# A four-layer graph network on one core: one preparation stage without a table of edge sums, and a dot-product stage that takes its border half first

## The chip, the cores and the metric

The kernel runs on 1 core of one Trainium2 chip. The metric is the device time of one execution in microseconds (us). Before the change it is 8218.03 us, the median of 3 runs (8207.54 to 8227.17).

## The reference, cut to what matters

A graph of 6250 nodes with 64 features and 200000 edges, sorted by destination node, goes through four residual layers, each behind a layer norm and a ReLU:

```
def gat_conv(...):                                   # layer 0, 3 heads of 64
    loop_attr = segment_sum(edge_attr, dst) / max(count, 1)
    src, dst = src + loop, dst + loop                # a loop edge per node
    logits = a_src[src] + a_dst[dst] + a_edge        # then LeakyReLU, softmax over dst
    out = segment_sum(alpha * xs[src], dst)
...
summed = segment_sum(x[src], dst); x = summed / max(count, 1)        # layer 1, three times
...
out = segment_max(relu([x_i, x_j - x_i] @ W1 + b1) @ W2 + b2, dst)   # layer 2
...
a = sum(h[src] * h[dst]); neigh = segment_sum(h[src] * a, dst)       # layer 3
return neigh @ fc_weight.T
```

The loop edge of layer 0 needs, for each node, the mean of the edge term of the logits over the edges that enter it. That mean comes from running sums of the edge terms along the sorted edge list.

## The kernel before, in words

Nodes are padded to 6272, 49 blocks of 128. Edges are padded to 98 rows of 2048 (for scans along the sorted list) or, turned, to columns of 128 edges (tiles). Each stage is a function with one block of code per engine, whose instructions stand in the order in which they are written; engines wait for each other by counting semaphores, and a stage ends when all of its engines have come to the end of their code.

**The head of the program.** `phase_search` (line 273) computes layer norm and ReLU of the input (VectorE to line 440), the table of layer 0 (features and the source logits, line 441 on), three edge logit heads (lines 451 and 453) and the flags of the sorted list (lines 463 to 467). Beside this POOL gathers 50 tiles of destination numbers (line 333) at places that were found by a coarse search, and VectorE compares and counts them (lines 422 and 426), which gives the first edge of each node. Some 40 small operations turn that into positions and rows (lines 471 to 505).

`phase_dest` (line 510) starts after that. POOL scatters the destination logits of the 49 blocks to the first edges of the nodes in the table `filled` (line 564). ScalarE copies the logit heads, TensorE transposes them into rows, VectorE scans them (line 631), exchanges carries between the rows (lines 632 to 639) and scans again with the carries (line 642). These running sums of the edge terms are stored as the table `edge_sums` (line 591) and gathered back at the last edge of each node (line 570, 49 gathers). VectorE then computes keys and cells for the edge matrix (lines 647 to 679; "the key chain" below), waits for the filled table (loaded at line 594), spreads it by scans along the list (line 685), and TensorE's transposes and VectorE's adds bring it into the logits (line 690).

In both stages SyncE issues clears of the edge matrix `adj` in DRAM (line 270), 34 in the first stage and 52 in the second; 16 more are in the attention stage.

**The attention stage** (`phase_gat`, line 693) loops over 196 chunks of 8 tiles. For each, POOL issues 8 gathers of node rows and 4 indirect writes into `adj`; the results of each chunk are stored as rows of 200 floats (line 817 copies a head). `phase_gat_out` (line 988) gathers one such row per node in seven sets and finishes the layer.

**The dot-product stage** (`phase_dot`, line 1770) multiplies a matrix of node products with `adj`, 128 rows at a time, and sums by node. It has 13 chunks of 512 columns in two halves: half 0 with 7 chunks, half 1 with 6, the last of them with the border columns (sums of runs that are cut between partitions). The items of a half are 49 row blocks times its chunks, 343 and 294. For an item TensorE computes scores into PSUM (line 1853), VectorE multiplies them with a piece of `adj` (line 1921) and TensorE adds the product into an accumulator in PSUM (line 1861). After a half ScalarE copies the accumulators into `wide` (line 1905). After the second half `fc` is applied block by block (line 1872), with two products more per block that spread the border sums by a 0/1 matrix `pick` (line 1887, `pick` made at line 1929); VectorE adds the result to `x` (line 1937) and SyncE stores all of it at once (line 1820).

The halves are walked by this list, whose order the three engines share:

```
steps = [(half, i) for half in range(2) for i in range(NB)]
items = [(q, half, i, c) for q, (half, i) in enumerate(steps) for c in order(half)]
```

## Time and profile before

| | us |
|---|---|
| median of 3 runs | 8218.03 (8207.54 to 8227.17) |
| the profiled execution | 8183.02 |
| its span | 8181.2 |
| PE busy | 4432.4 (54%) |
| DVE busy | 4796.6 (59%) |
| ACT busy | 791.9 (10%) |
| POOL busy | 4923.9 (60%) |

PE is TensorE, DVE VectorE, ACT ScalarE, POOL GpSimd; PEld is TensorE's weight load, and SPq and ACTq are the DMA issues of SyncE and ScalarE. The profiled execution is one run of its own; its time is 35 us under the median. A busy share is an average over stages with different limits, so rows are read by stage. In a timeline row the first number is the start in us from the beginning of the span, the second the time that the group of `xN` like instructions takes, and in brackets stands the idle time of the engine ahead of it and what ended it. A matmul of 32-bit data leaves two records per product.

### The profile page before, as it was taken

The numbers are of one execution on the slowest core, as the hardware profiler recorded it, in microseconds if no ns is written. First come the engines' busy times: TensorE is split into PE (matmuls) and PEld (weight loads), VectorE is DVE, ScalarE is ACT, GpSimd is POOL, SyncE is SP. The second block draws the span as 40 slices with busy tenths as digits, with TensorE's granted clock in tenths as the row PEclk, the third lists the DMA queues.
The fourth block names the chain that finished last, engine by engine and source line by source line (L and its number), as shares of the span: only waits on it lengthen the run. The fifth ranks groups of instructions, "written<-read, shape, count | busy, mean of one in ns | idle before, by whom it ended". The sixth has DMA issues, their size and how long they took to land. (4 is left out here: it accounts for less than half of the span.)

```text
span 8181.2 us, 84218 instructions
## 1 busy us (share of the span) xinstructions
PE 4432.4 (54%) x22318; PEld 2820.2 (34%) x22318; DVE 4796.6 (59%) x8983; ACT 791.9 (10%) x2298; POOL 4923.9 (60%) x5013
## 2 busy tenths in 40 slices
PE   2166666666666666332000999734444444436999
PEld 2155454444544454231000544422222222222223
DVE  7699999999999999678930000123333333325555
ACT  1011111111111111010000000011111111100000
POOL 6777777777777777677775000177777777761000
PEclk8555555555555555555555999756666666668999
DMA  9633333333333333300002988433333333333332
GB/s 329 232 97 102 96 97 97 101 97 97 99 100 97 97 100 98 102 8 1 0 0 61 387 315 314 165 97 106 105 105 105 106 104 106 103 84 120 119 118 90
DMA packets 463691, 973.12 MB, mean 119 GB/s; under 512 B 161870, under 2 KB 246854, under 8 KB 443199
## 3 DMA queue, kind: packets, MB, share of 16 engines
q1 hardware_dynamic: 299184, 831.57, 28.1%
q0 software_dynamic: 160848, 118.47, 9.5%
q10 hardware_dynamic: 3496, 21.03, 0.7%
q8 instruction: 87, 1.43, 0.1%
q14 instruction: 76, 0.62, 0.0%
HBM read 597.56 MB, written 373.05 MB: 119 GB/s over the span
## 5 line engine op out<-in xcount | busy, mean ns | idle before, releaser
L754 POOL DMA_INDIRECT ga_rows<-table,all_src x1568 | 1541.1, 983 | 491.7 <-issue 470.0
L125 POOL DMA_INDIRECT adj<-gr_value,gr_cell x1568 | 1530.5, 976 | 492.2 <-issue 481.1
L1263 POOL DMA_INDIRECT em_rows<-table,em_index x1568 | 1479.5, 944 | 486.9 <-issue 454.2
L120 DVE TENSOR_SCALAR_CACHE_REDUCE gr_same<-gr_key,gr_query 128x784 bf16<-128x784 f32 (+31 forms) x1568 | 1186.1, 822 | 1.7 <-issue 1.3
L1348 PE MATMUL li_acc<-li_adj,li_parts 128*64 128x512 f16 (+1 forms) x5733 | 673.9, 372 | 705.8 <-DMA li_adj<-adj 684.5
L1699 DVE TENSOR_TENSOR_SCAN em_run<-em_flags,em_run,em_ps_m 128x512 f32<-128x512 bf16 x196 | 250.8, 1280 | 1336.5 <-PE em_ps_m L1680 1336.5
L1247 PE MATMUL ga_ps_r<-all_ident,ga_scaled 128*128 128x128 f32 x2352 | 583.8, 420 | 765.3 <-DVE ga_run L932 765.3
L1247 PE MATMUL em_ps_r<-all_ident,em_rows 128*128 128x128 f32 x784 | 218.7, 435 | 1118.0 <-DMA em_rows<-table,em_index 1118.0
L932 DVE TENSOR_TENSOR_SCAN ga_run<-ga_keep,ga_entry,ga_ps_r 128x512 f32<-128x512 bf16 x588 | 730.4, 1271 | 69.5 <-DVE ga_entry_d L927 38.1
L1247 PEld LDWEIGHTS ga_ps_r<-all_ident,ga_scaled 128*128 128x128 f32 x2352 | 474.3, 224 | 854.0 <-issue 837.9
L1247 PE MATMUL ga_ps_b<-all_ident,ga_run 128*128 128x128 f32 x2352 | 586.8, 399 | 300.8 <-ACT ga_back L817 300.0
L1348 PEld LDWEIGHTS li_acc<-li_adj,li_parts 128*64 128x64 bf16 x5733 | 344.3, 109 | 1034.0 <-DVE li_parts L1429 706.3
L817 ACT COPY ga_back<-ga_ps_b 128x512 f32<-128x512 f32 x588 | 344.0, 585 | 2559.8 <-PE ga_ps_b L1247 2559.8
L1921 DVE TENSOR_TENSOR dt_prod<-dt_ps_s,dt_adj 128x512 f32<-128x512 f32 (+1 forms) x637 | 403.7, 675 | 304.6 <-PE dt_ps_s L1853 284.6
L1247 PEld LDWEIGHTS ga_ps_b<-all_ident,ga_run 128*128 128x128 f32 x2352 | 420.4, 208 | 454.3 <-issue 375.5
L1226 POOL DMA_INDIRECT filled<-et_at_dst,all_start_row x49 | 47.0, 958 | 834.6 <-DVE et_at_dst L1536 820.0
L1247 PEld LDWEIGHTS em_ps_r<-all_ident,em_rows 128*128 128x128 f32 x784 | 140.3, 217 | 1182.5 <-DMA em_rows<-table,em_index 1182.5
L1442 DVE COPY li_edge<-li_acc 128x128 f32<-128x128 f32 x3 | 0.9, 291 | 657.4 <-PE li_acc L1358 657.4
L1680 PE MATMUL em_ps_m<-em_hidden,em_w 128*128 128x512 f32 x392 | 375.5, 1061 | 3.1 <-ACT em_hidden L1667 3.1
L916 DVE TENSOR_TENSOR ga_scaled<-ga_rows,ga_weight 128x512 f32<-128x512 f32 x588 | 372.9, 689 | 4.8 <-ACT ga_weight L831 4.8
L1861 PE MATMUL dt_acc<-dt_prod,dt_node 128*64 128x512 f32 (+1 forms) x1274 | 366.8, 609 | 2.2 <-ACT dt_wide L1905 2.2
L1853 PE MATMUL dt_ps_s<-dt_chan 64*128 64x512 f32 (+1 forms) x1274 | 360.5, 634 | 0.6 <-ACT dt_chan L1895 0.6
(351 smaller groups left out, 6357.2 us busy)
## 6 DMA issues: line engine op xcount, KB each, us to landing
li_adj<-adj SPq DMA_DIRECT2D x147, 1632.0 KB, 8.9
sums_heads<-ga_back SPq DMA_DIRECT2D x196, 800.0 KB, 3.6
adj<-gr_zero SPq DMA_DIRECT2D x102, 784.0 KB, 4.6
filled<-gr_zero SPq DMA_DIRECT2D x196, 256.0 KB
em_fill<-filled SPq DMA_DIRECT2D x196, 256.0 KB, 3.5
em_flags<-flags SPq DMA_DIRECT2D x392, 128.0 KB, 3.5
sums<-em_back SPq DMA_DIRECT2D x196, 256.0 KB, 2.1
dt_adj<-adj SPq DMA_DIRECT2D x49, 896.0 KB, 4.7
```

The source lines that it names most:

```text
L120: return nc.vector.tensor_scalar(self.same[:, slot, 0:upto], self.key[:, run, 0:upto], self.query[:, run, at], 0.0, ALU.is_equal, ALU.add, ...
L125: return pool.indirect_dma_start(d["adj"], bass.IndirectOffsetOnAxis(self.cell[:, run, e:e + 1], 0), self.value[:, run, e:e + 1], None)
L754: pool.indirect_dma_start(rows[:, b, u * TW:(u + 1) * TW], None, d["table0"], bass.IndirectOffsetOnAxis(m.src[:, c * U + u:c * U + u + 1], ...
L916: nc.vector.tensor_tensor(scaled[:, b % 2, hd, :].rearrange("p (i s w) -> p i s w", i=PER, s=STREAMS), rows[:, b, :].rearrange("p (s i w) ...
L932: nc.vector.tensor_tensor_scan(run[:, b % 2, hd, :], keep[:, b, :], ps_r[:, (b * HEADS + hd) % 2, :], entry[:, b % 2, hd:hd + 1], ALU.mult ...
L1247: last = nc.tensor.transpose(out[:, i * P:(i + 1) * P], rows[:, i * P:(i + 1) * P], ident)
L1263: pool.indirect_dma_start(rows[:, b, slot(u) * D:(slot(u) + 1) * D], None, table, bass.IndirectOffsetOnAxis(index[:, b, u:u + 1], 0)).then ...
L1348: last = nc.tensor.matmul(acc[out, bank, 0:span(k)], parts[:, h, i, :], adj[:, q % ABUFS, k * CHUNK:k * CHUNK + span(k)], start=i == 0 and ...
L1680: nc.tensor.matmul(w.ps_m[:, b % 2, :], w2[:, :], hidden[:, b % 2, :], start=True, stop=True).then_inc(w.message, 1)
L1853: nc.tensor.matmul(ps_s[:, t % SBANKS, 0:n], chan[rows_of, i * P:(i + 1) * P], chan[rows_of, o:o + n], start=True, stop=True).then_inc(pai ...
L1861: nc.tensor.matmul(acc[part * D:(part + 1) * D, bank, 0:width(half, c)], node[:, i, :], prod[:, t % PBUFS, 0:width(half, c)], start=i == 0 ...
L1921: nc.vector.tensor_tensor(prod[:, t % PBUFS, 0:n], ps_s[:, t % SBANKS, 0:n], adj[:, q % DBUFS, c * CHUNK:c * CHUNK + n], ALU.mult).then_in ...
```

## The change

**One preparation stage.** `phase_prep` takes the place of `phase_search` and `phase_dest`, and one border between stages is gone. The table of h is copied behind the three logit heads; flags come ahead of them. The transposes of the heads, the local scans, the carries and the three scans with carries stand ahead of VectorE's wait for the gathered destination tiles. The running sums go back to columns by TensorE transposes, and ScalarE copies them to `edge.sum`; there is no `edge_sums` table, no store and no gather of it. Start positions are computed first of the small operations, and POOL's scatters wait for them alone; the load of the filled table waits for the scatters alone.

```diff
-                act.wait_ge(scattered, 16 * NB)
-                act.wait_ge(cells_ready, 1)
...
-            for b in range(NB):
-                pool.indirect_dma_start(m.edge_sum[:, b, :], None, d["edge_sums"], bass.IndirectOffsetOnAxis(m.end_pos[:, b:b + 1], 0)).then_inc(gathered, 16)
...
-CLEARS = (34, 86, NPAD * WCOL // P // TILES // CLEAR)
+CLEARS = (52, 86, NPAD * WCOL // P // TILES // CLEAR)
...
+            for hd in range(HEADS):
+                act.wait_ge(sums_t, hd + 1)
+                for a in range(A):
+                    nc.scalar.copy(by_row(edge.sum, a, hd), split(ps_w[:, :, 0:ROWP], a)).then_inc(sums_taken, 1)
+            act.wait_ge(scattered, 16 * NB)
+            act.dma_start(fill, d["filled4"][0:ROWS, :].rearrange("(p e) w -> p e w", p=ROWP)).then_inc(fill_in, 16)
```

(The lines on ScalarE and POOL are cut from the two old functions and the new one; in the new stage SyncE issues 52 clears, then the store of the start rows, which waits for them to be computed, then 34 clears.)

**Attention stage.** The row of a chunk's result is 204 floats wide. ScalarE copies the chunk's edge sums into it, and the next stage takes the mean from the gathered row:

```diff
-SW = HEADS * D + 2 * AW
+SW = HEADS * D + 3 * AW
...
+                    nc.scalar.copy(back[:, b, :, HEADS * D + 2 * AW:HEADS * D + 2 * AW + HEADS].rearrange("p (i s) w -> p s i w", s=STREAMS),
+                                   edge.sum[:, bass.ds(c * U, U), :].rearrange("p (s i) w -> p s i w", s=STREAMS))
...
-                link(nc.vector.tensor_tensor(of(mean), m.edge_sum[:, lo:hi, 0:HEADS], bcast(of(m.inv_count), HEADS), ALU.mult))
-                link(nc.vector.tensor_tensor(of(mean), of(mean), bcast(of(m.has), HEADS), ALU.mult))
...
                 dve.wait_ge(gathered[g], 16 * n)
+                link(nc.vector.tensor_tensor(of(mean), sums[:, lo:hi, HEADS * D + 2 * AW:HEADS * D + 2 * AW + HEADS], bcast(of(weight), HEADS), ALU.mult))
+                link(nc.vector.tensor_tensor(of(own), of(own), of(mean), ALU.add))
+                link(nc.vector.scalar_tensor_tensor(falls[2], of(own), SLOPE, of(own), ALU.mult, ALU.max))
```

**Dot-product stage.** Half 1, which holds the border columns and blocks 28 to 48, comes first. Behind it, inside half 0, TensorE makes the border products (`borders`), adds the border sums of blocks 0 to 27 into the accumulators (`spread`, 14 products) and applies `fc` to blocks 28 to 48 in three sets (`FAR_SETS`), which stand in the list of items; VectorE adds each set to `x`, SyncE stores it at the end of its queue. After the last item blocks 0 to 27 are left, in seven sets of four (`NEAR_SETS`), one product per block, the copies to `wide` divided between ScalarE and VectorE, one store per two sets. All of `pick` is made before the first item. SyncE issues the load of the node table first, then the store of the mean; `x` and `fc` are loaded after the first four pieces of `adj`.

```diff
-        steps = [(half, i) for half in range(2) for i in range(NB)]
+        steps = [(half, i) for half in (1, 0) for i in range(NB)]
...
+        turns = {NB + 4 + 2 * g: blocks for g, blocks in enumerate(FAR_SETS)}
...
+            if q in turns:
+                items.append((q, half, i, None, turns[q]))
...
+            sp.dma_start(node[:, 0:NB, :], by_lane(d["table"])).then_inc(node_in, 16)
             sp.dma_start(by_node(d["mean"]), m.x[:, :, :]).then_inc(x_out, 16)
-            sp.dma_start(node[:, 0:NB, :], by_lane(d["table"])).then_inc(node_in, 16)
...
+                if half == 0 and i == 0 and c == 0:
+                    pe.wait_ge(wide_ready, UPS[1])
+                    borders()
...
+                if half == 0 and i == 2 and c == 0:
+                    spread()
...
+            for g, (lo, hi) in enumerate(NEAR_SETS):
+                bank = g % UPS[0]
+                pe.wait_ge(wide_dve if bank % 2 else wide_ready, bank // 2 + 1 + (0 if bank % 2 else UPS[1]))
                 for b in range(lo, hi):
+                    last = turned(near(g)[:, (b - lo) * D:(b - lo + 1) * D], b, lambda part: fc[:, part, :], True)
```

The order of the instructions shows the moves at three places. First POOL in the head of the program, from the gathers of the destination tiles (`se_edges`, `pr_halves` now) to the end of the preparation; `filled` is the table of destination logits, `de_entry` and `pr_entry` the logit with which a row of the list begins. Before:

```order
L333 DMA se_edges<-in_dst_tiles,se_where 128x128 x50
L276 UNCONDITIONAL_BRANCH
L206 ISA
L558 UNCONDITIONAL_BRANCH
L560 IOTA de_pad 128x8
L564 DMA filled<-de_value,all_start_pos 206976x4 x49
L567 DMA de_entry<-node,de_first_dst 98x4
L570 DMA all_edge_sum<-edge_sums,all_end_pos 128x4 x49
L513 UNCONDITIONAL_BRANCH
```

and now:

```order
L367 IOTA all_lane 128x1
L369 IOTA pr_pad 128x8
L373 DMA pr_halves<-in_dst_tiles,pr_where 128x128 x50
L377 DMA pr_entry<-node,pr_first_dst 98x4
L381 DMA filled<-pr_value,all_start_pos 206976x4 x49
L280 UNCONDITIONAL_BRANCH
```

The 49 gathers of edge sums are gone, the one gather of entries stands ahead of the scatters, and the scatters are POOL's last work of the stage.

Second VectorE, around its wait for the gathered tiles. Before, the compare (line 422) follows the flags (lines 466 and 467):

```order
L466 TENSOR_SCALAR se_flags<-se_flags 98x2048
L467 TENSOR_SCALAR se_flags<-se_flags 98x2048
L422 TENSOR_TENSOR se_less<-se_edges,all_node_no 128x6400
L426 TENSOR_REDUCE se_count<-se_less 128x50
L471 SCALAR_TENSOR_TENSOR se_begin<-se_group,se_count 128x50
L472 TENSOR_TENSOR se_degree<-se_begin 128x49
```

and now (the compare is line 520, the scans with carries line 585):

```order
L577 COPY pr_tail_t<-pr_banks 3x98
L578 COPY pr_unbroken_t<-pr_banks 3x98
L579 SCALAR_TENSOR_TENSOR pr_carry_t<-pr_unbroken_t,pr_tail_t 3x98
L581 COPY pr_carry<-pr_banks 98x3
L585 SCALAR_TENSOR_TENSOR pr_attr<-pr_keep,pr_carry,pr_halves 98x2048 x3
L520 TENSOR_TENSOR pr_halves<-pr_halves,all_node_no 128x6400
L524 TENSOR_REDUCE pr_count<-pr_halves 128x50
L591 SCALAR_TENSOR_TENSOR pr_begin<-pr_group,pr_count 128x50
```

The carries and scans that stood in the second stage now stand ahead of the compare.

Third TensorE at the end of the program. Before, each block takes one product with `fc` (line 1872) and two with `pick` (line 1887) after the last item:

```order
L1872 MATMUL dt_ps_s<-dt_fc,dt_wide 128x64
L1887 MATMUL dt_ps_s<-dt_border,dt_pick 128x64 x2
L1872 MATMUL dt_ps_s<-dt_fc,dt_wide 128x64
L1887 MATMUL dt_ps_s<-dt_border,dt_pick 128x64 x2
L1773 UNCONDITIONAL_BRANCH
```

and now:

```order
L1872 MATMUL dt_ps_s<-dt_chan 128x512 x2
L1907 MATMUL dt_acc<-dt_prod,dt_node 64x512 x4
L1856 MATMUL dt_ps_s<-dt_fc,dt_wide 128x64 x16
L1856 MATMUL dt_acc<-dt_fc,dt_wide 128x64 x12
L1764 UNCONDITIONAL_BRANCH
```

with the products of `pick` inside the second half, the first of them in one piece:

```order
L1891 MATMUL dt_acc<-dt_pick,dt_border 64x512 x14
L1907 MATMUL dt_acc<-dt_prod,dt_node 64x512 x2
L1872 MATMUL dt_ps_s<-dt_chan 128x512 x2
```

After the last item (lines 1872 and 1907 are its scores and its add) 28 small products are left, where before there were 49 times three.

## Rows read from the trace of the kernel before

**Rows 1.** Busy time, attention stage: window, PE, PEld, DVE, ACT, POOL, clock, DMA, GB/s.

```profile
330.00:3300.00 2970.00, 1848.88 (x8783) 1459.16 (x8784) 2720.93 (x5294) 425.58 (x1336) 2262.46 (x2311) 0.55 0.35 102
```

**Rows 2.** Timeline, ends of two stages: start, us, engine, line, operation, count, idle, releaser.

```profile
145.08 1.00 POOL L564 DMA_INDIRECT filled<-de_value,all_start_pos  x1 [0.73 <-DVE de_value L624]
...
237.27 1.52 POOL L564 DMA_INDIRECT filled<-de_value,all_start_pos  x1 [0.30 <-issue]
...
259.74 0.34 ACTq L594 DMA_DIRECT2D de_scratch<-filled  x1
...
276.30 13.52 DVE L685 TENSOR_TENSOR_SCAN de_spread<-de_keep,de_entry,de_scratch 98x2048 f32<-98x2048 bf16 x3 [16.66 <-DMA de_scratch<-filled]
...
301.83 2.95 DVE L690 TENSOR_TENSOR gat_logit<-gat_logit,de_ps_w 128x392 f32<-128x392 f32 x4 [3.03 <-PE de_ps_w L617]
...
318.34 0.94 POOL L570 DMA_INDIRECT all_edge_sum<-edge_sums,all_end_pos  x1 [0.30 <-issue]
...
329.98 1.27 DVE L892 COPY ga_pick<-all_ident 6x64 f32<-6x64 f32 x6 [25.20 <-PEq L207]
```

**Rows 3.** Timeline of the product stage: start, switch of halves, end.

```profile
7421.19 0.33 SPq L1806 DMA_DIRECT2D mean<-all_x  x1
...
7435.27 13.80 PE L1843 MATMUL dt_ps_s<-all_ident,dt_node 128*64 128x128 f32 x204 [112.48 <-DMA dt_node<-table]
...
7458.43 1.93 PE L1861 MATMUL dt_acc<-dt_prod,dt_node 128*64 128x512 f32 x4
...
7829.59 1.97 PE L1861 MATMUL dt_acc<-dt_prod,dt_node 128*64 128x512 f32 x2 [2.18 <-ACT dt_wide L1905]
...
8134.64 1.07 ACT L1905 COPY dt_wide<-dt_acc 128x512 f32<-128x512 f32 x2 [305.10 <-PE dt_acc L1861]
...
8170.70 0.39 SPq L1820 DMA_DIRECT2D out<-dt_x  x1
```

**Rows 4.** Busy time by engine, last products and what follows them.

```profile
8000.00:8134.00 134.00, 134.00 (x519) 32.42 (x516) 80.71 (x131) 0.00 (x0) 0.00 (x0) 1.00 0.33 104
8134.00:8171.00 37.00, 34.28 (x300) 33.43 (x298) 13.16 (x21) 1.87 (x5) 0.00 (x0) 1.00 0.00 1
```

**Rows 5.** Timeline of VectorE, ScalarE and POOL inside the first two stages.

```profile
114.70 0.94 POOL L333 DMA_INDIRECT se_edges<-in_dst_tiles,se_where  x1 [0.30 <-issue]
...
119.05 6.82 DVE L422 TENSOR_TENSOR se_less<-se_edges,all_node_no 128x6400 f32<-128x6400 int32 x1 [12.95 <-DMA se_edges<-in_dst_tiles,se_where]
...
144.31 0.22 DVE L623 MEMSET de_value<- 128x196 f32 x1 [1.58 <-PEq L207]
...
149.32 3.12 ACT L587 COPY de_logit<-gat_logit 128x392 f32<-128x392 f32 x4 [60.54 <-issue]
...
182.53 0.16 DVE L639 COPY de_carry<-de_ps_z 98x3 f32<-98x3 f32 x1 [0.58 <-PE de_ps_z L611]
...
186.43 13.24 DVE L642 TENSOR_TENSOR_SCAN de_sums<-de_keep,de_carry,de_logit_r 98x2048 f32<-98x2048 bf16 x3
...
199.59 0.14 DVE L647 CAST all_run_end<-de_before 128x2 f32<-128x2 int32 x1
```

**Rows 6.** Busy time by engine, four stretches of the first stage.

```profile
51.43:58.87 7.44, 2.36 (x11) 1.78 (x11) 7.11 (x7) 1.01 (x2) 5.61 (x7) 1.00 0.98 359
58.87:67.49 8.62, 8.62 (x39) 7.18 (x38) 8.44 (x5) 1.88 (x4) 7.40 (x5) 1.00 0.92 336
100.25:106.12 5.87, 0.00 (x0) 0.00 (x0) 5.80 (x4) 0.00 (x0) 4.96 (x4) 1.00 1.00 348
132.74:142.75 10.01, 0.00 (x0) 0.00 (x0) 8.59 (x41) 0.00 (x0) 0.00 (x0) 1.00 0.18 67
```

**Rows 7.** Timeline of POOL, one scatter beside a scan.

```profile
176.09 4.56 POOL L564 DMA_INDIRECT filled<-de_value,all_start_pos  x1 [0.30 <-issue]
```

**Rows 8.** Timeline of SyncE's queue, the clears of the edge matrix.

```profile
25.20 106.04 SPq L270 DMA_DIRECT2D adj<-gr_zero  x34
...
145.08 145.72 SPq L270 DMA_DIRECT2D adj<-gr_zero  x52
```

More of the change, by code:

```diff
@@ L689, in _ @@
                 for a in range(A):
-                    nc.vector.tensor_tensor(by_row(a, hd), by_row(a, hd), split(ps_w[:, :, 0:ROWP], a), ALU.add).then_inc(joined, 1)
+                    nc.vector.tensor_tensor(by_row(edge.logit, a, hd), by_row(edge.logit, a, hd), split(ps_w[:, :, 0:ROWP], a), ALU.add).then_inc(joined, 1)
 def phase_gat(nc, m, d, edge, g):
@@ L1855, in add, with spread @@
+            def spread():
+                pe.wait_ge(pick_ready, 1)
+                for u in range(UPS[0]):
+                    for r in range(RUNS):
+                        for c in (u, u + UPS[0]):
+                            if c < CHUNKS_IN[0]:
+                                part = c // UPS[0]
+                                nc.tensor.matmul(acc[part * D:(part + 1) * D, u, :], border[:, 0, r, :], pick[:, r, c * CHUNK:(c + 1) * CHUNK], start=False, stop=False)
             def add(t):
-                q, half, i, c = items[t]
+                q, half, i, c, blocks = items[t]
+                if blocks:
+                    pe.sem_inc(added, 1)
+                    return
@@ L1896, in _ @@
             act.wait_ge(wide_clear, 1)
[L1897 to L1905 removed]
+            act.wait_ge(added, ends[NB - 1])
```

553 lines of the change are left out of this document (281 added, 272 removed).

## The prediction, made before the change was run

> **What bounds the kernel now.** I read the busy time by stage first. From 330 to 3300 us, the attention stage, POOL has 2311 instructions in 2970 us, one each 1.29 us, and nothing else is near its limit but VectorE (2721 busy); ScalarE has 426 us of work there [rows 1]. So that stage, and the one after it, run at the pace of indirect transfers. The change adds ScalarE work to the first and takes one VectorE operation per set from the other, so neither should move. What the change can move is the head of the program and its tail.
>
> The head is read from the timeline. The program's first two stages end with POOL: VectorE's last add of the destination term ends at 301.83 + 2.95 = 304.78, but POOL's last gather of edge sums ends at 319.28, and the attention stage's first instruction stands at 329.98, 10.7 us later [rows 2]. At the end of the first stage, where POOL had been done since 115.64, the next stage's first instruction waited only 1.58 us [rows 5]. I therefore read the 10.7 us as the price of a POOL transfer that finishes last.
>
> The tail is read from the product stage. It starts at 7421.19, TensorE gets its node table at 7435.27, and from there to 8134 it works without a gap: 134 of 134 us, clock 1.00, 519 records at four a product, 1.03 us per product or 0.52 for each of its two matmuls [rows 3, 4]. After the last product come 37 us with TensorE busy in small products (300 records, two each: 150 products in 34.28 us, 0.229 us apiece), and one store from 8170.70 to the end at 8181.2 [rows 3, 4]. From 8134.64 to the end is 46.6 us.
>
> **The head, step by step.** I follow the path that will set the end.
>
> 1. VectorE, from 51.43. The table copy and weight folds (7.44), three logit heads (3 x 8.62) and the flags (5.87) stand in another order, but all are still there [rows 6]: 51.43 + 7.44 + 25.86 + 5.87 = 90.6. ScalarE's copies of the logits stand behind its table and node stores, so they start at about 92.4 (an estimate, 1.8 for three short copies and two DMA issues; between 91 and 95).
> 2. Logit copies, transposes, three local scans and the carry: 149.32 to 182.69, 33.4 us [rows 5]. Carry at 125.8. Then three scans of 13.24 us end at 139.1.
> 3. These 47 us formerly stood behind the search; now they stand before VectorE's wait on the 50 gathers of edge tiles. Those were issued to 115.64 and landed at 119.05 [rows 5], with VectorE idle in the end. Now scans run beside them, and an indirect issue under a scan took 4.56 instead of 0.94 us [rows 7]. Were all six scans to catch one: 119.05 + 6 x 3.62 = 140.8. So the tiles arrive between 119 and 141, at the worst 1.7 us after the scans. I take 139.1.
> 4. Compare and count: 119.05 to 132.74, 13.7 us [rows 5, 6]. Of the 41 small operations that follow, 10.01 us or 0.244 each [rows 6], seven now come before the scatters: 139.1 + 13.7 + 1.7 = 154.5. In the old kernel the first scatter was at 145.08 [rows 2]; it starts 9 us later.
> 5. VectorE goes on: 34 small operations (8.3), to 162.8, then the key chain, 199.59 to 259.74, 60 us [rows 5, 2]: to 222.9.
> 6. POOL has the 49 scatters. In the 8.3 us it issues 6 at 1.25. Under the key chain one takes 1.52 + 0.30 = 1.82 us [rows 2], so 33 go in 60 us, and ten are left: 222.9 + 12.5 = 235.4. Bounds: all at 1.25, 215.8; all at 1.82, 243.7. I take 235.4 because the rows beside this very chain show 1.82. The landing costs 115.64 to 119.05, 3.4.
> 7. The load of the filled table, 16.6 us, from 259.74 to 276.30, then scans, transposes and adds, 28.5 us, to 304.78 [rows 2]. Both stay. In the old kernel they waited for the key chain, now for the scatters: 238.8 + 16.6 + 28.5 = 283.9. POOL is long idle by then, so 1.6 us more: **285.5 against 329.98, -44 us**.
>
> What is removed: the store of the edge sums and 49 POOL gathers, whose end was the stage's. In their place stand 48 TensorE transposes and 12 ScalarE copies; they run beside the key chain, where both engines idle, so I cost them at nothing. If that cover were gone they would cost as much as the logit copies, about 30 us.
>
> What else must be over by then: SyncE's 86 clears of the edge matrix. 34 took 106.04 us (3.12 each) and 52 took 145.72 (2.80) [rows 8]. Now 52 come first: 25.2 + 52 x 3.12 = 187, the store of the start rows (ready at about 158) goes out without a pause, and 34 x 2.80 more end at 283; a small load behind them needs some 2 us. So **the clears end within a few us of the other chain**. DMA moves 336 to 359 GB/s beside the first run of them and is at a share of 0.18 in the pause between the two [rows 6]; that pause, 131 to 145, is gone, and a 3 MB store as well, so they may end near 270. I take the chain of step 7.
>
> On step 6 the Trainium skill speaks against me: its page "SBUF — State Buffer", section "Who interferes with whom", says that GpSimd's descriptor writing is locked out only by VectorE operations in a two-port mode, and that tensor_tensor was not seen to stall such transfers. By it the scatters would go at 1.25 and the sum would be some 11 us better. The trace disagrees: 1.52 us beside tensor_tensor operations and 4.56 beside a scan, against 0.94 alone.
>
> **Attention stage.** One ScalarE copy per chunk, 196 in all, and rows of 816 instead of 800 bytes. ScalarE is busy 14% there [rows 1] and a chunk takes 12 POOL issues, 15.4 us: nothing, with bounds of 0 and the slower rival below.
>
> **The product stage.** Removed: the tail of 46.6 us. In its place: the wide copies, split over two engines (0.9; two took 1.07 [rows 3]), 28 small products (28 x 0.229 = 6.4), one add (under 0.9), and the store of the last four blocks. The old store of 6250 rows took 10.5 us; 512 rows are 0.9 of that by size, and I take 3.0, near the lower bound because a fixed part remains. Sum 11.2: **-35.4**.
>
> Added beside the products, on a TensorE that has no gap, so it counts in full: 21 far blocks x 3 products x 0.229 = 14.4; the spreading of the border sums, 14 products of 512 columns, 12 at 0.52 and two that share a half of the array and so run one after the other at 0.97 (1.93 for two such [rows 3]), 8.2; four border products, 0.9; the pause at the switch of halves, where one add already took 1.97 us at half the clock [rows 3], and the breaks at the far sets, 1.5 (0 to 4). **+25.0**. The product count stays 637. The 14 picks on VectorE move ahead of the first product, which TensorE's transposes of the node table cover (13.80 us [rows 3]).
>
> SyncE now issues the node load ahead of the mean store, both of the same size (6272 nodes of 64 floats); TensorE waited 14 us for the two [rows 3]. Half would be 7; nothing is the other end, if the two still share the queue. I take **-4**. Product stage: -35.4 + 25.0 - 4 = **-14.4**.
>
> **Sum**: -44 - 14 = -58 us. The profiled execution took 8183.02 (span 8181.2) and would take 8125; it lies 35 us under the median of 8218.03, which I lower by the same 58: **8160**.
>
> **Rivals.** A measurement here tells about 0.2% (16.4 us) from no change.
>
> - The 10.7 us stay, because the stage's drain costs that for another reason: head -35, total -49, 8169. For it: I have only two such joints in this trace. Chance 0.10.
> - The clears become the end: at 3.12 throughout, 25.2 + 86 x 3.12 = 293.5, and 4 more for the load behind and the start: head -32, total -46, 8172. For it: they now meet the loads that formerly had the pause. Chance 0.10.
> - They cost 3.5 each, and the head gains nothing (25.2 + 86 x 3.5 = 326): total -14, 8204, no measurable change. Against: neither run of clears was over 3.12. Chance 0.06.
> - Scatters undisturbed, at 1.25 beside VectorE: they end at 215.8, but then the clears, not before about 270, set the end: head -55, total -69, 8149. Against: 1.82 in the same place [rows 2]. Chance 0.06. (It is what the Trainium skill's "SBUF — State Buffer" would make of step 6.)
> - TensorE's clock falls at the new breaks and the 25 us of added work run at half speed: +25, total -33, 8185. For it: the add at 1.97. Against: 1.00 in the old tail's small products [rows 4]. Chance 0.06.
> - **Slower.** The new ScalarE copy stands between the copies of the heads and of the top logits; if it lengthens the attention chunk's pace, 196 chunks pay. Break-even is 58 / 196 = 0.30 us a chunk. At 0.4 it is +78, 8238. Against: ScalarE idles 86%. Chance 0.04.
>
> My forecast has 0.58. Range 8130 to 8192: it holds the forecast and the rivals from 8149 to 8185, with 12 us below 8142 for a clear queue near 270 together with a cheap last store, and leaves out the last two. Faster by over 0.2%: 0.58 + 0.10 + 0.10 + 0.06 + 0.06 = 0.90. Within 0.2%: 0.06. Slower: 0.04.
>
> **What would show it.** First attention instruction near 286, with the last scatter near 235 and POOL idle before the stage's end; a fill load at about 239; SyncE's last clear between 270 and 285. If the last scatter ends near 216, step 6 is wrong; if VectorE waits at the compare past 141, step 3. In the product stage, TensorE's start at 10 instead of 14 us into the stage, 14 products of 512 columns and three far sets inside the second half at clock 1.00, and some 11 us from the last product to the end. The attention stage's chunk pace must stay at 15.4 us; if it rises, the prediction falls.

## The result, and the profile after

| | before | after |
|---|---|---|
| median (executions) | 8212.78 (4) | 8130.23 (4) |
| lowest to highest | 8207.47 to 8227.17 | 8125.86 to 8134.27 |
| ratio | | 0.9897, 95% interval [0.9881, 0.9912] |
| profiled execution | 8183.02 | 8129.13 |
| its span | 8181.2 | 8127.2 |

The change gains 82.6 us at the median, where 58 were forecast; 8130.23 lies at the lower edge of the range. From profile to profile it gains 53.9, 4 less than forecast. Both differences have to be explained, and they have different causes.

The kernel before has executions of two lengths, and its profiled one is of the shorter kind. In this study it was timed 82 times: 13 executions took 8177.8 to 8187.8 us, 69 took 8205.7 to 8227.2, and none lay between.

The profiled spans split in three. To the attention stage's first instruction: 329.98 before [rows 2], 289.89 after, -40.1. From there to the product stage's first instruction: 7091.2 (7421.19 - 329.98) and 7096.3 (7386.19 - 289.89), +5.1. The product stage: 760.0 and 741.0, -19.0. The sum is -54.0.

First the head, in the timeline of the changed kernel (start, us, engine, line, operation, count, idle and releaser), SyncE's clears among it:

```profile
29.74 152.08 SPq L273 DMA_DIRECT2D adj<-gr_zero  x52
...
95.69 3.11 ACT L420 COPY gr_key<-gat_logit 128x392 f32<-128x392 f32 x4 [8.08 <-DVE pr_value L567]
...
128.90 0.16 DVE L581 COPY pr_carry<-pr_banks 98x3 f32<-98x3 f32 x1 [0.58 <-PE pr_banks L478]
...
129.10 13.52 DVE L585 TENSOR_TENSOR_SCAN pr_attr<-pr_keep,pr_carry,pr_halves 98x2048 f32<-98x2048 bf16 x3
...
142.65 6.83 DVE L520 TENSOR_TENSOR pr_halves<-pr_halves,all_node_no 128x6400 f32<-128x6400 int32 x1
...
159.24 1.01 POOL L381 DMA_INDIRECT filled<-pr_value,all_start_pos  x1 [20.37 <-issue]
...
180.54 1.52 POOL L381 DMA_INDIRECT filled<-pr_value,all_start_pos  x1 [0.30 <-issue]
...
183.70 88.87 SPq L273 DMA_DIRECT2D adj<-gr_zero  x34
...
239.05 0.96 POOL L381 DMA_INDIRECT filled<-pr_value,all_start_pos  x1 [0.30 <-issue]
...
242.80 0.32 ACTq L435 DMA_DIRECT2D pr_halves<-filled  x1
...
260.31 13.53 DVE L674 TENSOR_TENSOR_SCAN pr_attr<-pr_keep,pr_entry,pr_halves 98x2048 f32<-98x2048 bf16 x3 [33.77 <-DMA pr_halves<-filled]
...
285.83 2.95 DVE L679 TENSOR_TENSOR gat_logit<-gat_logit,pr_banks 128x392 f32<-128x392 f32 x4 [3.03 <-PE pr_banks L483]
...
289.89 1.27 DVE L883 COPY ga_pick<-all_ident 6x64 f32<-6x64 f32 x6 [1.11 <-PEq L210]
```

Against [rows 2] and [rows 5]: the carry and the scans with carries (L581, L585) now stand ahead of the compare (L520), the scatters (L381) run from 159.24 to 240.01, the fill load is issued at 242.80 in place of 259.74, and no gather of edge sums stands at the end. The last add of the destination term ends at 288.78 and the next stage's first copy comes 1.11 us later, where [rows 2] had 25.20 us of idle VectorE.

Next the busy time by engine: the attention stage, three places inside the products (the switch of halves, the spreading of border sums, a set of far blocks), and the end.

```profile
290.00:3260.00 2970.00, 1847.93 (x8773) 1456.37 (x8773) 2718.07 (x5290) 433.97 (x1521) 2262.91 (x2310) 0.56 0.33 102
...
7714.00:7722.00 8.00, 7.27 (x34) 2.46 (x32) 3.70 (x8) 1.97 (x5) 0.00 (x0) 1.00 0.34 117
...
7734.50:7741.60 7.10, 7.10 (x33) 2.51 (x32) 1.29 (x2) 0.00 (x0) 0.00 (x0) 1.00 0.14 58
...
7760.80:7766.50 5.70, 5.70 (x51) 5.61 (x52) 0.69 (x1) 0.00 (x0) 0.00 (x0) 1.00 0.50 161
...
8116.00:8124.00 8.00, 6.74 (x57) 6.33 (x56) 4.23 (x9) 1.07 (x2) 0.00 (x0) 1.00 0.28 69
```

POOL has 2310 instructions in 2970 us beside 2311 in [rows 1]; ScalarE's work grew by 8 us. The spreading fills 7.10 of 7.10 us (the last of its 14 products run among the adds that follow), a far set of eight blocks 5.70 of 5.70, all at clock 1.00. At the switch TensorE is idle for 0.73 us. In the stretch at the end, which begins with the last product's copies to `wide`, it is busy for 6.74 of 8 us, still at 1.00.

Last the ends of the product stage in the timeline, to be held against [rows 3]:

```profile
7386.19 0.78 SPq L1809 DMA_DIRECT2D dt_node<-table  x1
...
7396.52 14.27 PE L1849 MATMUL dt_ps_s<-all_ident,dt_node 128*64 128x128 f32 x204 [110.53 <-DMA dt_node<-table]
...
8116.31 1.07 ACT L1929 COPY dt_wide<-dt_acc 128x512 f32<-128x512 f32 x2 [396.66 <-PE dt_acc L1907]
...
8116.95 3.79 PE L1856 MATMUL dt_ps_s<-dt_fc,dt_wide 128*128 128x64 f32 x32 [0.68 <-ACT dt_wide L1929]
```

TensorE starts 10.33 us into the stage (14.08 before), and from the copies to `wide` to the end are 10.9 us (46.6 before).

### The profile page after: what moved, and what is told of

It is laid out like the page before. It is cut to its first block and busy times, and to the rows that moved or that the text cites. A ratio compares the mean times of both kernels' runs of the same rounds, so it can differ in the third digit from the quotient of the medians.

```text
span 8127.2 us, 84495 instructions
## 1 busy us (share of the span) xinstructions
PE 4435.8 (55%) x22286; PEld 2817.0 (35%) x22286; DVE 4793.8 (59%) x8986; ACT 809.7 (10%) x2504; POOL 4873.2 (60%) x4964
## 5 line engine op out<-in xcount | busy, mean ns | idle before, releaser
L1970 DVE TENSOR_TENSOR dt_prod<-dt_ps_s,dt_adj 128x512 f32<-128x512 f32 x637 | 403.7, 675 | 298.0 <-PE dt_ps_s L1872 232.4
L1907 PE MATMUL dt_acc<-dt_prod,dt_node 128*64 128x512 f32 x1274 | 366.2, 608 | 0.0
L1872 PE MATMUL dt_ps_s<-dt_chan 64*128 64x512 f32 x1274 | 360.7, 633 | 0.6 <-ACT dt_chan L1936 0.6
```

Of the source, the lines that this page charges most:

```text
L1872: nc.tensor.matmul(ps_s[:, t % SBANKS, 0:n], chan[rows_of, i * P:(i + 1) * P], chan[rows_of, o:o + n], start=True, stop=True).then_inc(pai ...
L1907: nc.tensor.matmul(acc[part * D:(part + 1) * D, bank, 0:width(half, c)], node[:, i, :], prod[:, t % PBUFS, 0:width(half, c)], start=i == 0 ...
L1970: nc.vector.tensor_tensor(prod[:, t % PBUFS, 0:n], ps_s[:, t % SBANKS, 0:n], adj[:, q % DBUFS, c * CHUNK:c * CHUNK + n], ALU.mult).then_in ...
```

## The experiments

Every kernel below was timed beside the kernel before, on the same chip. An execution of the longer kind is called long.

**Two reruns and two halves.** The kernel before again, the changed kernel again, the new preparation alone and the new product stage alone. For the preparation alone `phase_dot` of the kernel before is put back whole:

```diff
-        steps = [(half, i) for half in (1, 0) for i in range(NB)]
+        steps = [(half, i) for half in range(2) for i in range(NB)]
...
-            for g, (lo, hi) in enumerate(NEAR_SETS):
+            for g, (lo, hi) in enumerate(SETS):
```

and for the product stage alone the kernel before gets the new `phase_dot` with its three lists of sets.

> The kernel before, unchanged, timed against itself. Its profiled execution took 8183 us, its other executions 8207 to 8227, while the changed kernel's profiled execution (8129) lies among its other executions (8126 to 8134). Theory A (chance: the old kernel has executions of both lengths, and the profiled one was a short one): times spread from about 8183 to 8227, the median over 8200. Theory B (chip or session: the profiled execution was on another occasion): all times of this call lie close together, near 8183 or near 8213. In either case the profile of this run, if it comes out near 8213, shows by stage where the 30 us are: theory A1, in the head (329.98 to the start of the attention stage becomes 340 to 360); theory A2, in the attention stage or the stages shared with the new kernel (lengths 3100.3, 1027.8 and 2956.5 rise); theory A3, in the product stage (760.0 rises).

> The new preparation stage, attention copy and gathered mean, with the product stage of before. By the two profiles the head gave -40.1 us and the stages behind it +2 to +6, the product stage -19.0. Theory of additive parts: 35 to 41 us under the kernel before by its profiled execution, so about 8145. If the old kernel's long executions (theory A1) are a matter of its head, this kernel's executions lie close together near 8145 to 8150 and the median ratio is about 0.992; if of its product stage, its executions spread by 20 us or more and lie at 8165 to 8190.

> The two old head stages with the new product stage. Additive by the profiles: 19 us under the kernel before, so about 8162 to 8164 by a short execution and 8190 to 8195 if the old kernel's long executions come from its head (theory A1, executions spread as those of before do). If they come from the product stage (A3), executions lie close together near 8163. By my prediction's terms: -14.4.

> The changed kernel, unchanged, on the same chip and in the same rounds as the other three: 8126 to 8134 again, and the sum of the two parts, if they add: its gain against before equals the gain of the preparation alone plus that of the product stage alone, within 5 us.

Measured: the kernel before 8208.21 us over 12 executions, five of them at 8179.84 to 8185.8 and seven at 8208.03 to 8216.03; preparation alone 8174.54 (two of 12 at 8142.62 and 8145.44, the others at 8171.66 to 8181.94), ratio 0.9957 [0.9944, 0.9971]; product stage alone 8160.52 (8158.25 to 8168.43), ratio 0.995 [0.9931, 0.9969]; the changed kernel 8128.71, ratio 0.991 [0.9889, 0.9931]. The kernel before had a median of 8210.53 beside them, so the halves give -36 and -50, together -86, and the whole -82: they add up within the 5 us that were allowed.

The two lengths go with the old product stage: both kernels that have it show them, neither of those with the new one does. The profile of the kernel before again is a long execution. Its end, in the timeline:

```profile
8131.30 1.07 ACT L1905 COPY dt_wide<-dt_acc 128x512 f32<-128x512 f32 x2 [303.56 <-PE dt_acc L1861]
...
8133.04 0.63 PE L1872 MATMUL dt_ps_s<-dt_fc,dt_wide 128*128 128x64 f32 x4 [1.78 <-ACT dt_wide L1905]
...
8134.02 0.52 PE L1872 MATMUL dt_acc<-dt_fc,dt_wide 128*128 128x64 f32 x2 [0.35 <-ACT dt_border L1907]
...
8134.34 1.06 PE L1887 MATMUL dt_acc<-dt_border,dt_pick 128*128 128x64 f32 x4
...
8197.13 0.39 SPq L1820 DMA_DIRECT2D out<-dt_x  x1
```

and in the busy time by engine, with the granted clock as the third number from the right:

```profile
8000.00:8130.00 130.00, 130.00 (x504) 31.45 (x502) 78.08 (x126) 0.00 (x0) 0.00 (x0) 1.00 0.33 105
...
8134.00:8150.00 16.00, 15.97 (x76) 15.98 (x76) 2.02 (x3) 0.00 (x0) 0.00 (x0) 0.51 0.00 0
...
8150.00:8197.00 47.00, 46.84 (x220) 46.65 (x219) 8.87 (x14) 0.00 (x0) 0.00 (x0) 0.50 0.00 1
```

The same four border products, in the profiled execution that the prediction was made from:

```profile
8137.65 0.61 PE L1887 MATMUL dt_acc<-dt_border,dt_pick 128*128 128x64 f32 x4
```

The pause of 1.78 us behind the last add and the one of 0.35 us for the border copy are in both. In the long execution the four products then take 1.06 instead of 0.61 us, the granted clock is at its lower level (0.50, which is 1.2 GHz), and it stays there to the end of the small products, though TensorE is busy for 46.84 of 47 us. From 8131.30 to the end are 76.3 us, where the profiled execution had 46.6: 29.7 more. The preparation alone shows the same in its tail:

```profile
8100.00:8160.00 60.00, 60.00 (x283) 60.00 (x282) 10.76 (x16) 0.00 (x0) 0.00 (x0) 0.50 0.00 1
```

**Is it the pause, or are the small products enough?** Theory P: the pauses ahead of the small products make the clock fall. Theory S: products of 64 columns bring it down by themselves. The first kernel is the one before with products of 512 columns in both pauses (their result is overwritten unread); the second is the changed kernel with its far sets moved behind the last item's scores, where their 63 small products follow work without a gap (the last add's two matmuls of 512 columns fall among them).

```diff
+            for _ in range(2):
+                nc.tensor.matmul(ps_s[0:D, 0, :], node[:, 0, :], prod[:, 0, :], start=True, stop=True)
             pe.wait_ge(wide_ready, sum(UPS))
...
+            nc.tensor.matmul(ps_s[0:D, 0, :], node[:, 0, :], prod[:, 0, :], start=True, stop=True)
             pe.wait_ge(border_ready, 1)
```

```diff
-            if q in turns:
-                items.append((q, half, i, None, turns[q]))
+        items += [(len(steps) - 1, 0, NB - 1, None, blocks) for blocks in FAR_SETS]
```

> The kernel before, with three products of 512 columns into an unused part of PSUM added: two where TensorE waits for ScalarE's copies after the last add, one where it waits for the copy of the border (they change no output). The old kernel takes 8180 us in about one execution of five and 8210 in the others, and in a long one TensorE's clock is at half through its 150 small products. Theory P (the fall needs the pause ahead of them): no execution over 8195, the median near 8181, clock 1.00 through the small products. Theory S (the small products themselves make it fall): most executions near 8210, as before.

> The changed kernel with its three far sets (63 small products, 14 us) moved out of the second half to behind the last item's scores, ahead of the seven near sets (28 products, 6.4 us). No pause stands ahead of the far sets, one of about a microsecond ahead of the near sets. Theory P: the far sets run at clock 1.00, the time stays within 6 us of the changed kernel's 8129 (the near sets may fall). Theory S: the clock falls inside the far sets and 14 to 20 us are lost in most executions: 8143 to 8149.

Measured: 8183.73 (8176.18 to 8187.07, six executions, none long, while eight of ten of the kernel before beside it were), ratio 0.997 [0.9958, 0.9982]; and 8127.86 (8124.44 to 8130.83). The small products of the first (149, two records each, and one filling product), in its busy time by engine:

```profile
8138.00:8173.00 35.00, 34.63 (x300) 33.62 (x300) 10.97 (x17) 0.27 (x1) 0.00 (x0) 1.00 0.00 1
```

and those of the far sets in the second (nearly all of the 63; two records each, and a last add of 512 columns):

```profile
8095.50:8109.50 14.00, 14.00 (x122) 13.12 (x120) 1.86 (x3) 0.00 (x0) 0.00 (x0) 1.00 0.10 27
```

Both at 1.00, so S is out; P stands so far. The near sets of the second, behind a pause that follows that add, run at the pace of the changed kernel:

```profile
8112.38 3.75 PE L1854 MATMUL dt_ps_s<-dt_fc,dt_wide 128*128 128x64 f32 x32 [0.77 <-ACT dt_wide L1927]
```

**Which pause?** Three kernels more: the one before with the first pause alone filled, the one before with the second alone filled (the two halves of the first diff above), and further below the changed kernel with a pause of its own.

> The kernel before with two products of 512 columns in front of the wait for the last copy alone (the pause of 1.78 us); the pause of 0.35 us for the border copy stays. A product of 512 columns more is some 0.5 us, mostly inside the old pause. Theory A (the pause of 1.78 us makes the clock fall): no long execution, all within 8176 to 8188, as with both pauses filled (8183.73). Theory B (the pause of 0.35 us, in the midst of the small products, makes it fall): four of five executions at 8205 to 8218, as in the kernel before. Theory C (it takes both): no long execution here and none with the second pause alone filled.

> The kernel before with one product of 512 columns in front of the wait for the border copy alone; the pause of 1.78 us stays. Theory A (the pause of 1.78 us decides): four of five executions at 8205 to 8218, median 8208 to 8212. Theory B (the pause of 0.35 us decides): no long execution, all within 8176 to 8190. Theory C (it takes both): none either.

Measured: first pause filled 8187.05 (8184.3 to 8189.1, five executions, none long), ratio 0.9965 [0.9951, 0.9978]; second filled 8214.42 (8208.53 to 8217.93, all 11 long), ratio 1.0001 [0.9992, 1.001]. All 15 executions of the kernel before that were timed beside them were long. Theory A holds: the pause of 1.78 us decides. With it filled, TensorE's timeline reads

```profile
8142.45 0.66 PE L1872 MATMUL dt_ps_s<-dt_fc,dt_wide 128*128 128x64 f32 x4 [0.61 <-ACT dt_wide L1907]
8143.46 0.43 PE L1872 MATMUL dt_acc<-dt_fc,dt_wide 128*128 128x64 f32 x2 [0.36 <-ACT dt_border L1909]
```

so 0.61 of the first pause and all of the second are left and the clock holds; with the second filled alone it is

```profile
8130.94 0.63 PE L1872 MATMUL dt_ps_s<-dt_fc,dt_wide 128*128 128x64 f32 x4 [1.78 <-ACT dt_wide L1906]
8131.50 1.48 PE L1880 MATMUL dt_ps_s<-dt_prod,dt_node 128*64 128x512 f32 x2
...
8133.39 1.06 PE L1888 MATMUL dt_acc<-dt_border,dt_pick 128*128 128x64 f32 x4
```

where even the filling product of 512 columns takes 1.48 us.

**The same pause in the changed kernel.** From the kernel with the far sets last: TensorE also waits for ScalarE's copies to `wide` ahead of them (and, as in that kernel, for VectorE's adds of the far sets ahead of the near sets); then the same with three products of 512 columns in that pause; then the copies made twice, so that the pause is longer.

```diff
+            pe.wait_ge(wide_ready, UPS[1] + 2)
+            for t in range(n, len(items)):
+                scores(t)
```

```diff
+            for _ in range(3):
+                nc.tensor.matmul(ps_s[0:D, SBANKS - 1, :], node[:, 0, :], prod[:, 0, :], start=True, stop=True)
```

```diff
+            for u in range(0, UPS[0], 2):
+                keep(nc.scalar.copy, 0, u).then_inc(wide_ready, 1)
+            act.wait_ge(wide_ready, UPS[1] + 2)
...
-            pe.wait_ge(wide_ready, UPS[1] + 2)
+            pe.wait_ge(wide_ready, UPS[1] + 4)
```

> The changed kernel with its 63 far products behind the last add as well, and a wait for ScalarE's two copies ahead of them: a pause of 1.3 to 1.8 us on TensorE stands ahead of 91 small products, as in the kernel before. Theory P (pause, then small products: the clock falls and stays): most executions 15 to 25 us longer than the kernel with the far sets behind gapless work (8128), near 8145 to 8152, a few near 8130; in a long one the far products run at clock 0.50. Theory S is already out; rival Q (the old fall belongs to something else in the old product stage, its order of halves or its border products): all executions near 8130.

> The same with three products of 512 columns (2.9 us, into an unused part of PSUM, they change no output) issued ahead of that wait, so that TensorE has no pause. Theory P: all executions near 8130 to 8133 again, clock 1.00 in the far products. Rival Q: as the kernel without the filling.

> The changed kernel with the far products behind the last item's scores and a pause in front of them, as once before, but ScalarE copies its two slices twice and TensorE waits for all four copies: the pause grows from 1.16 us to some 3.4 us, longer than the two of the kernel before together (2.13 us). If the length of the pause in front of the small products decides: some executions 15 to 22 us longer (the 150 small products at a granted clock of 0.50), at 8145 to 8155. If something else of the old tail decides: all executions at 8126 to 8136, 2 us above the kernel with the shorter pause (8128.13).

Measured: 8128.13 (8121.53 to 8131.2), 8131.9 (8129.74 to 8136.19), 8147.92 (8145.79 to 8150.82), four executions each; ratio of the last 0.9917 [0.9902, 0.9932]. What P expects of the first failed: none of its executions is longer. TensorE's timeline of that kernel:

```profile
8096.26 0.44 PE L1854 MATMUL dt_ps_s<-dt_fc,dt_wide 128*128 128x64 f32 x2 [1.16 <-ACT dt_wide L1931]
...
8111.19 5.11 PE L1854 MATMUL dt_ps_s<-dt_fc,dt_wide 128*128 128x64 f32 x32 [0.65 <-DVE dt_x L1964]
8116.09 5.33 PE L1854 MATMUL dt_acc<-dt_fc,dt_wide 128*128 128x64 f32 x24
```

and in the busy time by engine, the far products and the end of the near ones:

```profile
8096.20:8110.90 14.70, 14.28 (x126) 14.14 (x126) 1.63 (x3) 0.00 (x1) 0.00 (x0) 1.00 0.14 37
...
8116.00:8121.50 5.50, 5.42 (x26) 5.23 (x25) 1.31 (x4) 0.00 (x0) 0.00 (x0) 0.50 0.24 62
```

After the pause of 1.16 us the 63 far products (126 records) run at full clock. It falls behind the next pause, of 0.65 us, inside the last 28 products: they take 10.2 us (8111.19 to 8121.42), 6.5 in the changed kernel. With the 1.16 us filled the same happens behind the same 0.65:

```profile
8113.30 5.93 PE L1854 MATMUL dt_ps_s<-dt_fc,dt_wide 128*128 128x64 f32 x32 [0.65 <-DVE dt_x L1966]
```

With the copies made twice, the pause came out at 2.27, not the 3.4 that I had expected, and all four executions are some 20 us longer than with the shorter pause (91 small products stand behind it, not the 150 of the expectation):

```profile
8105.29 0.69 PE L1854 MATMUL dt_ps_s<-dt_fc,dt_wide 128*128 128x64 f32 x2 [2.27 <-ACT dt_wide L1931]
8105.77 1.06 PE L1866 MATMUL dt_ps_s<-dt_border,dt_pick 128*128 128x64 f32 x4
```

So a pause ahead of small products brings the fall in the new stage as in the old one, and how long it is matters. Its length is not all: 0.65 us behind 63 small products brought the fall in both profiles above, while the changed kernel's 0.67 to 0.68 us, behind products of 512 columns, did not in any of the seven profiles that have its end.

**The clears, and POOL finishing last.** Two questions on the head: 16 clears fewer before the attention stage, left to it instead; and one POOL gather more, behind 11 of the 12 last adds (theory G: a POOL transfer that finishes last delays the next stage's start by about 10.7 us).

```diff
-CLEARS = (52, 86, NPAD * WCOL // P // TILES // CLEAR)
+CLEARS = (52, 70, NPAD * WCOL // P // TILES // CLEAR)
```

```diff
+            pool.wait_ge(joined, HEADS * A - 1)
+            pool.indirect_dma_start(late[:, :], None, d["node4"], bass.IndirectOffsetOnAxis(first_dst[:, 0:1], 0)).then_inc(late_in, 16)
+            pool.wait_ge(late_in, 16)
```

> The changed kernel with 70 clears of the edge matrix in the preparation and 32 in the attention stage, where there were 86 and 16. Step 7 of the prediction kept the 16.6 us of the filled table's load, which here ends 17.5 us after its issue at 242.8 beside the last clears. Theory C (the load shares the DMA engines with the clears): clears end near 240, the load takes 9 to 11 us, attention starts 6 to 8 us earlier (near 282 to 284), total -6 to -8, unless the attention stage's fifth chunk, which waits for all clears, gives it back. Rival (the load has its own limit): 17 us, attention start near 290, no gain.

> The changed kernel with one more POOL gather in the preparation, issued when eleven of the twelve last adds are done, so that a POOL transfer ends last again; its data are not used. Theory G (a POOL transfer that finishes last costs 10.7 us to the next stage): the attention stage's first instruction comes 10 to 11 us after the end of that gather's issue, near 299 to 300 instead of 289.9. Rival 1 (only its landing counts, 3 to 4 us): near 293 to 294. Rival 2 (the gap belonged to 49 gathers in a row, or to the stage): near 290 to 291.

Measured with fewer clears: 8159.11 (8155.92 to 8160.91), some 30 us slower than the changed kernel. Its timeline:

```profile
241.69 0.32 ACTq L435 DMA_DIRECT2D pr_halves<-filled  x1
...
285.99 1.27 DVE L883 COPY ga_pick<-all_ident 6x64 f32<-6x64 f32 x6 [1.11 <-PEq L210]
...
352.39 16.57 SPq L273 DMA_DIRECT2D adj<-gr_zero  x8
...
373.49 0.99 POOL L130 DMA_INDIRECT adj<-gr_value,gr_cell  x1 [33.80 <-issue]
```

The fill load, issued at 241.69, lets the scan behind it start at 256.40, 14.7 us later (17.5 in the changed kernel), and attention starts 3.9 us earlier, but the last eight of the clears are issued until 368.96 and POOL's first write into `adj`, which waits for all clears, follows at 373.49: POOL idles 33.80 us. Theory C has the direction alone: the load became 2.8 us shorter, not the 6 to 8 expected, and the attention stage gave back many times that. With the gather more, one execution was taken, of 8135.91 us:

```profile
288.79 0.98 POOL L384 DMA_INDIRECT pr_late<-node,pr_first_dst  x1 [47.66 <-DVE gat_logit L683]
...
300.56 1.26 DVE L887 COPY ga_pick<-all_ident 6x64 f32<-6x64 f32 x6 [11.36 <-PEq L210]
```

The gather's issue ends at 289.77 and the next stage starts at 300.56, 10.79 us later, where the changed kernel needs 1.11. G is confirmed at its size, in this one execution.

**The scans of the edge sums elsewhere.** They are moved from ahead of the compare to behind the key chain and behind a wait for the scatters; the second kernel leaves the wait out.

```diff
+            dve.wait_ge(scattered, 16 * NB)
+            for hd in range(HEADS):
+                if hd >= 2:
+                    dve.wait_ge(sums_t, hd - 1)
+                nc.vector.tensor_tensor_scan(spread[:, hd % 2, :], keep[:, :], logit_r[:, hd, :], carry[:, hd:hd + 1], ALU.mult, ALU.add).then_inc(sums_ready, 1)
```

(Cut: the same lines taken out ahead of the compare, and on ScalarE the load of the filled table, now issued ahead of the copies of the sums.)

```diff
-            dve.wait_ge(scattered, 16 * NB)
```

> The changed kernel with its three scans of edge sums (13.5 us, transposes and copies with them) moved from ahead of VectorE's compare to behind the key chain and behind a wait for the scatters, where VectorE idles 33.8 us for the filled table; the compare writes in place and the logits keep their own room. By the path of steps 3 to 7: the compare starts when the tiles land (131 to 135 instead of 142.7), the scatters start near 149 to 151 instead of 159.2 and end near 231, the table's load is issued near 233, attention starts near 280 to 283 instead of 289.9: -7 to -10 us, unless the clears (over at 272.6 in the changed kernel) and the load behind them hold the stage to 276. Rival (the scatters don't set the load, or the load takes so much longer beside the clears): attention start near 287 to 290, no gain.

> The same without the wait for the scatters: the three scans stand right behind the key chain, beside the last ten scatters. By step 6 (an issue under a scan takes 4.6 instead of 0.95 us) three scatters take 13.5 us there where some eleven would go at 1.25, and the last scatter comes 8 to 10 us later than in the kernel with the wait, near 239: attention start near 287 to 290, no gain over the changed kernel. Rival (only operations in a two-port mode hold POOL up, and a scan is none): the last scatter comes near 231 as with the wait, attention start near 277 to 281, as fast as that kernel or faster.

Measured: 8123.37 (8120.62 to 8128.21), ratio 0.99 [0.9882, 0.9919], and 8134.77 (8129.76 to 8137.88). The timeline of the first:

```profile
137.51 6.83 DVE L586 TENSOR_TENSOR pr_halves<-pr_halves,all_node_no 128x6400 f32<-128x6400 int32 x1 [8.46 <-DMA pr_halves<-in_dst_tiles,pr_where]
...
237.67 0.32 ACTq L433 DMA_DIRECT2D pr_halves<-filled  x1
...
286.47 1.26 DVE L886 COPY ga_pick<-all_ident 6x64 f32<-6x64 f32 x6 [1.11 <-PEq L210]
```

The compare now waits for the tiles (8.46 us), which land 6.8 us behind their last issue, later than expected. The load of the filled table goes out 5.1 us earlier (237.67 for 242.80), but the scan behind it starts 19.2 us after that, at 256.90, and the wait that ends last there is for TensorE's transposes of the moved sums. So of 7 to 10 us only 3.4 are gained at the attention start, and 8123.37 can't be told from the changed kernel's medians of 8128.71 and 8130.23 in other timings. Without the wait three scatters fall under a scan; one of them, with what follows:

```profile
226.08 4.21 POOL L383 DMA_INDIRECT filled<-pr_value,all_start_pos  x1 [0.30 <-issue]
...
247.05 0.32 ACTq L433 DMA_DIRECT2D pr_halves<-filled  x1
...
293.87 1.27 DVE L885 COPY ga_pick<-all_ident 6x64 f32<-6x64 f32 x6 [1.11 <-PEq L210]
```

Three of 4.15 to 4.21 us in place of 0.96, and attention 7.4 us later than with the wait. A VectorE scan does hold up POOL's indirect issue. The Trainium skill's page "SBUF — State Buffer", section "Who interferes with whom", says that a VectorE operation with two inputs in SBUF contends with a GpSimd instruction that reads SBUF and not with one that only writes it, and infers that descriptor generation needs the write side. By that a scan, which has two such inputs, would not hold POOL up; these rows disagree. (POOL's issue also reads its positions from SBUF; no run here tells whether that is what meets the scan.)

## Why the prediction was right or wrong

- **The step that failed** is "Removed: the tail of 46.6 us", together with the last step, "it lies 35 us under the median of 8218.03, which I lower by the same 58". The tail's mechanism was right and its size was that of an uncommon execution: 69 of 82 executions are, by their length, of the kind whose profile has a tail of 76.3 us (clock 0.50 behind the pause of 1.78). The changed kernel's tail of 10.9 us has no such second kind: its nine timed executions lie between 8122.8 and 8134.3. The ledger: 53.9 from profile to profile, plus 29.8 by which the profiled execution of before lay under its median of 8212.78, less 1.1 by which that of after lies under its own, is 82.6. The 35 us were a sign that I saw and did not cost: I carried them over to the changed kernel whole, though one stage held nearly all of them and the change removes it. Shown by the two pauses filled (no long execution), by the first alone (none) and by the second alone (all long).
- **Luck**: that 53.9 lies near 58 is in part luck. The head came out 4.4 us short and the stages between took 5.1 us more, which the prediction had at nothing; the product stage gave 4.6 us more.
- The rival of the clock was wrong in its place. I set the fall against the new breaks and argued from "1.00 in the old tail's small products"; it was the old tail that fell, and the new breaks of 0.73 and 0.68 us did not bring it.
- **Head**: -40.1 for -44.5, by the right mechanism. Steps 1 to 4 were 4.7 us short: ReLU ended at 53.7 instead of 51.4, the logit copies started at 95.69 (92.4), the compare at 142.65 (139.1), the first scatter at 159.24 (154.5). Step 2's 33.4 us came out as 33.4. Step 6 was right in sum: 49 scatters in 80.8 us for 80.9, 1.52 each under the key chain. Landing 2.8 (3.4), load 17.5 (16.6), scans and adds 28.5 (28.5), joint 1.11 (1.6).
- **POOL's 10.7 us**: read from two joints only, confirmed by the added gather (10.79).
- **Clears**: the last at 272.6, as my lower guess of 270; not the end, but the fill load beside them takes 17.5 us and with 16 fewer 14.7.
- **Attention**: "neither should move" holds within a few us. In the ten profiles with the new copy (without that of fewer clears) the stage takes 3099.7 to 3104.1 us, in the six without it 3096.3 to 3102.7. The means lie 2.8 us apart, 0.014 per chunk, but the ranges overlap, so that the copy costs this is not shown; it is far from the 0.30 of the slower rival. Of the 5.1 us between the profiled pair 2.4 lie in this stage and 2.7 behind it, where no run shows a cause.
- **Product stage**: in the profiled pair -19.0 for -14.4. TensorE's start -3.75 (-4). Tail 46.6 to 10.9 (11.2). Between them (7435.27 to 8134.64 before, 7396.52 to 8116.31 after) 699.4 became 719.8, +20.4 for +25.0: far sets as forecast (5.7 for eight blocks), spreading 7.1 (8.2); with borders at the forecast 0.9, breaks come out 2.0 us better than before and not 1.5 worse, since the old switch's pause of 2.18 us and its add at half the clock [rows 3] are gone; the prediction's "it works without a gap" had passed over them. Against a long execution (787.7) the stage gains 46.7. One count was off and changes no sum: the 300 records of [rows 4] are 149 small products and one matmul of 512 columns, not 150 small ones.

## What to carry to other kernels

Hold the profiled execution's time against the timed ones before taking terms from it; if it lies apart, look for one stage with two lengths, and take a profile of each kind. A wait of a microsecond or two that TensorE makes ahead of a long run of small products can cost many times its own length by the clock behind it (here 29.7 us behind 1.78): fill it, or put the small products inside larger ones. A stage that ends with a POOL indirect transfer hands on some 10 us later than one that ends with VectorE (here 10.7 and 10.8 us against 1.1 and 1.6), so order its work so that POOL is done first; and what is moved out of a stage (the clears) has to be early enough for the first that waits for it in the next.

## What the runs showed of the hardware

- TensorE's granted clock fell from 1.00 to 0.50 behind a pause of 1.78 us followed by small products in 69 of 82 executions of the kernel before, in 11 of 11 with the second pause filled and in 10 of 12 with the new preparation alone (judged by their length; a profile of each shows the clock), and behind one of 2.27 us in four of four. Behind 1.16 us it held for 63 small products and then fell behind 0.65 us; behind 0.61 to 0.77 us that followed products of 512 columns it held. Once down it stayed down through 63 us of TensorE at work on small products. Why 13 of 82 executions escape stays open.
- The pause of 2.18 us at the old switch of halves has products of 512 columns behind it. In the profile of [rows 3] the clock was 0.50 behind it too (7829.59 to 7831.49) and 1.00 again from 7833.20 on; of the six profiles that have this pause the first add behind it took 1.93 to 1.97 us in two and 1.07 us in four.
- POOL's indirect issue: 0.96 us alone, 1.52 beside tensor_tensor, 4.15 to 4.21 beside a scan.
- The last of 50 gathered tiles landed 3.4 us behind its issue in [rows 5] and 6.8 us in the kernel with the scans later, both while SyncE's clears were being issued; the cause of the difference is open.
